# Splitting the weights of a two-layer attention kernel by pair of heads instead of by block of input channels

## The edit

Loads, stages and splits of the weights go by pair of heads, as four 128x384 parts each. A table (`WEIGHT_SETS`) gives for each set the layer, pair and slots in which its four parts are split; pair 1 of layer 0 is split in the opening, between maxima. Layer 1's weights are loaded and split through all pairs of layer 0 and the first pair of layer 1. The projection gets its own stage (`proj_in`) that holds two of its four tiles, and is split in pair 2 of each layer. To make room, `row_max` shrinks to 8 columns that lie ahead of the identity matrix, and the transpose reads 128 columns from there.

```diff
@@ -51,14 +51,16 @@
 LAST_SUM_SLOTS = {29: (0,), 30: (1,), 31: (2, 3)}
-REST_WEIGHT_ACTS = {9: 1, 10: 2, 12: 3}
-REST_WEIGHT_SLOTS = {0: 1, 1: 2, 2: 3}
+OPEN_WEIGHT_ACTS = {8: 0, 9: 1, 10: 2, 12: 3}
+OPEN_WEIGHT_MAXIMA = {1: 0, 3: 1, 5: 2, 7: 3}
 X_SUM_PAIR = 3
...
 X_SQUARE_SLOTS = {13: 0, 17: 1, 21: 2, 25: 3}
-PROJ_WEIGHT_PAIR = 1
-PROJ_WEIGHT_SLOTS = {20: 0, 22: 1, 24: 2, 26: 3}
-QKV_WEIGHT_SLOTS = {6: 0, 7: 1, 16: 2, 20: 3}
+QKV, PROJ = "qkv", "proj"
+WEIGHT_SETS = (((0, 0), (QKV, 0, 2), (18, 20, 22, 24)), ((0, 1), (QKV, 0, 3), (3, 5, 7, 9)),
+               ((0, 1), (QKV, 1, 0), (20, 22, 24, 26)), ((0, 2), (PROJ, 0), (4, 6, 22, 24)),
+               ((0, 2), (QKV, 1, 1), (8, 10, 18, 20)), ((0, 3), (QKV, 1, 2), (7, 9, 11, 13)),
+               ((1, 0), (QKV, 1, 3), (18, 20, 22, 24)), ((1, 2), (PROJ, 1), (4, 6, 22, 24)))
@@ -193,7 +195,9 @@
-    W_PAIR0, W_REST, W_PROJ0, W_QKV1, W_PROJ1 = range(0, 5 * CT, CT)
+    WEIGHTS = {(*at, t): (name, k) for at, name, slots in WEIGHT_SETS for k, t in enumerate(slots)}
+    in_time = [((QKV, 0, p), k) for p in range(2) for k in range(CT)] + [WEIGHTS[at] for at in sorted(WEIGHTS)]
+    W_DONE = {it: n + 1 for n, it in enumerate(in_time)}
@@ -208,7 +212,8 @@
         w_lo = sb("w_lo", [P, CT, 4 * C], F16)
-        w_in = sb("w_in", [P, 2, 3 * C], F32)
+        w_in = sb("w_in", [P, 2, CT, PW], F32)
+        proj_in = sb("proj_in", [P, CT // 2, C], F32)
@@ -236,7 +241,8 @@
         squares = p_lo[:, :, :, :].rearrange("p b (t c) n -> p (b t) (c n)", c=N // COLS)
-        ident = sb("ident", [P, P], F32)
+        rows_ident = sb("rows_ident", [P, MT + P], F32)
+        row_max, ident, full_rows = rows_ident[:, 0:MT], rows_ident[:, MT:MT + P], rows_ident[:, 0:P]
         group_mean = sb("group_mean", [P, P], F32)
@@ -272,7 +277,8 @@
         w_loaded = [sem(f"w_loaded{k}") for k in range(CT)]
-        rest_loaded = [sem(f"rest_loaded{k}") for k in range(CT)]
+        pair_loaded = [sem(f"pair_loaded{p}") for p in range(1, PAIRS)]
+        next_loaded = [sem(f"next_loaded{n}") for n in range(2)]
         proj_loaded, params_loaded = sem("proj_loaded"), sem("params_loaded")
@@ -322,13 +328,15 @@
-        def stage(k):
-            if k < 2:
-                return w_in[:, k, :]
-            return y[:, :, :].rearrange("p a n -> p (a n)")[:, (k - 2) * 3 * C:(k - 1) * 3 * C]
-        proj_stage = w_in[:, :, :].rearrange("p a n -> p (a n)")[:, 0:CT * C].rearrange("p (k n) -> p k n", k=CT)
+        def stage(L, p):
+            if L or p < 2:
+                return w_in[:, p % 2, :, :]
+            return y[:, :, :].rearrange("p a n -> p (a n)")[:, (p - 2) * CT * PW:(p - 1) * CT * PW]\
+                .rearrange("p (k n) -> p k n", k=CT)
+        def pair_cols(p):
+            return slice(p * PW, (p + 1) * PW)
@@ -345,6 +353,12 @@
             return {0: (x_low, k + 1), 1: (x_low, CT + 1 + k // 2) if k in (0, CT - 1) else (x_low_pool, k)}[L]
+        def weight_parts(name, k, w):
+            if name[0] == PROJ:
+                return w[:, k, 3 * C:4 * C], proj_in[:, k % 2, :]
+            return w[:, k, pair_cols(name[2])], stage(*name[1:])[:, k, :]
@@ -379,38 +393,50 @@
+            def load_proj(L, part):
+                if part or L:
+                    sp.wait_ge(w_low, W_DONE[(PROJ, L if part else L - 1), 1 if part else CT - 1])
+                k = 2 * part
+                sp.dma_start(proj_in[:, :, :], w_proj[L][k * P:(k + 2) * P, :].rearrange("(k p) n -> p k n", p=P))\
+                    .then_inc(proj_loaded, 16)
+            def load_next(p, before):
+                sp.wait_ge(w_low, W_DONE[before, CT - 1])
+                sp.dma_start(stage(1, p), w_qkv[1][:, pair_cols(p)].rearrange("(k p) n -> p k n", p=P))\
+                    .then_inc(next_loaded[p % 2], 16)
             def attend(L):
...
                             copy_q(L, p + 1, h)
-                    if L == 0 and p == PAIRS - 1:
-                        for k in range(2, CT):
-                            sp.wait_ge(w_low, W_QKV1 + k - 1)
-                            sp.dma_start(w_in[:, k - 2, :], w_qkv[1][k * P:(k + 1) * P, :]).then_inc(w_loaded[k], 16)
                     place_shift(L, p, 1)
...
                             copy_k(L, p + 1, h)
-                    if p == 0:
-                        sp.wait_ge(w_low, (W_REST, W_QKV1)[L] + CT)
-                        sp.dma_start(proj_stage, w_proj[L].rearrange("(k p) n -> p k n", p=P)).then_inc(proj_loaded, 16)
-                    if L == 0 and p == 2:
-                        sp.wait_ge(w_low, W_PROJ0 + CT)
-                        for k in range(2):
-                            sp.dma_start(w_in[:, k, :], w_qkv[1][k * P:(k + 1) * P, :]).then_inc(w_loaded[k], 16)
+                    if L == 0 and p == 0:
+                        load_next(0, (QKV, 0, 0))
+                        load_next(1, (QKV, 0, 1))
+                    if L == 0 and p > 1:
+                        load_next(p, (QKV, 1, p - 2))
+                    if L == 1 and p == 0:
+                        load_proj(1, 0)
+                    if p == 2:
+                        load_proj(L, 1)
                     if p < PAIRS - 1:
...
             for k in range(CT):
-                sp.dma_start(stage(k)[:, 0:PW], w_qkv[0][k * P:(k + 1) * P, 0:PW]).then_inc(w_loaded[k], 16)
+                sp.dma_start(stage(0, 0)[:, k, :], w_qkv[0][k * P:(k + 1) * P, pair_cols(0)]).then_inc(w_loaded[k], 16)
                 sp.dma_start(x_f32[:, k, :], x[k * P:(k + 1) * P, :]).then_inc(x_loaded[k], 16)
             sp.dma_start(params[:, :], params_dram).then_inc(params_loaded, 16)
-            for k in range(CT):
-                sp.dma_start(stage(k)[:, PW:3 * C], w_qkv[0][k * P:(k + 1) * P, PW:3 * C]).then_inc(rest_loaded[k], 16)
+            for p in range(1, PAIRS):
+                sp.dma_start(stage(0, p), w_qkv[0][:, pair_cols(p)].rearrange("(k p) n -> p k n", p=P))\
+                    .then_inc(pair_loaded[p - 1], 16)
+            load_proj(0, 0)
             open_layer(0)
@@ -777,17 +804,24 @@
         def _(act):
-            def weights_high(n, target, source):
+            def weights_high(name, k):
+                target, source = weight_parts(name, k, w_hi)
                 act.activation(target, source, ACT.Copy, scale=WEIGHT_SCALE).then_inc(w_high, 1)
-            def rest_weights(k):
-                act.wait_ge(rest_loaded[k], 16)
-                weights_high(W_REST + k, w_hi[:, k, PW:3 * C], stage(k)[:, PW:3 * C])
+            def later_weights(name, k):
+                if name[0] == PROJ:
+                    act.wait_ge(proj_loaded, 16 * (2 * name[1] + k // 2 + 1))
+                elif name[1] == 0:
+                    act.wait_ge(pair_loaded[name[2] - 1], 16)
+                else:
+                    act.wait_ge(next_loaded[name[2] % 2], 16 * (name[2] // 2 + 1))
+                    act.wait_ge(g_made, INDEX[("v", 0, name[2], 1)] + 1)
+                weights_high(name, k)
...
                 for n, (what, it, *h) in enumerate(open_acts):
-                    if L == 0 and n in REST_WEIGHT_ACTS:
-                        rest_weights(REST_WEIGHT_ACTS[n])
+                    if L == 0 and n in OPEN_WEIGHT_ACTS:
+                        later_weights((QKV, 0, 1), OPEN_WEIGHT_ACTS[n])
                     act.wait_ge(open_made, L * len(OPEN_MADE) + OPEN_MADE[it] + 1)
@@ -849,15 +883,8 @@
                             evict(of_layer(L, it))
-                        if p == PROJ_WEIGHT_PAIR and t in PROJ_WEIGHT_SLOTS:
-                            k = PROJ_WEIGHT_SLOTS[t]
-                            act.wait_ge(proj_loaded, 16 * (L + 1))
-                            weights_high((W_PROJ0, W_PROJ1)[L] + k, w_hi[:, k, 3 * C:4 * C], proj_stage[:, k, :])
-                        if L == 0 and p == PAIRS - 1 and t in QKV_WEIGHT_SLOTS:
-                            k = QKV_WEIGHT_SLOTS[t]
-                            act.wait_ge(w_loaded[k], 32)
-                            act.wait_ge(g_made, INDEX[("v", 0, PAIRS - 1, 1)] + 1)
-                            weights_high(W_QKV1 + k, w_hi[:, k, 0:3 * C], w_in[:, k % 2, :])
+                        if (L, p, t) in WEIGHTS:
+                            later_weights(*WEIGHTS[L, p, t])
                         if L == 0 and p == X_SUM_PAIR and t in X_SQUARE_SLOTS:
@@ -885,11 +912,10 @@
                 act.wait_ge(w_loaded[k], 16)
-                weights_high(W_PAIR0 + k, w_hi[:, k, 0:PW], stage(k)[:, 0:PW])
+                weights_high((QKV, 0, 0), k)
                 act.wait_ge(x_loaded[k], 16)
...
             act.wait_ge(const_ready, 1)
-            rest_weights(0)
             open_layer(0)
@@ -910,8 +936,10 @@
         def _(dve):
-            def weights_low(n, target, high, source):
-                dve.wait_ge(w_high, n + 1)
+            def weights_low(name, k):
+                high, source = weight_parts(name, k, w_hi)
+                target, _ = weight_parts(name, k, w_lo)
```

(33 more changed lines are left out.)

## What the kernel has to compute

```python
# layer 0
qkv = jnp.einsum('oc,bcn->bon', w_qkv, xf)
attn = jnp.einsum('bhdn,bhdm->bhnm', q, k) * scale
attn = jax.nn.softmax(attn, axis=-1)
out = jnp.einsum('bhnm,bhdm->bhdn', attn, v)
out = jnp.einsum('oc,bcn->bon', w_proj, out)
return group_norm(out) * gamma + beta + x
# layer 1
h = group_norm(x, norm_w, norm_b)
qkv = conv1x1(h, qkv_w, qkv_b)
attn = jax.nn.softmax(jnp.einsum('bhci,bhcj->bhij', q, k) * scale, axis=-1)
h = jnp.einsum('bhij,bhcj->bhci', attn, v)
return x + conv1x1(h, proj_w, proj_b)
```

## Where the time went without the edit

| what | before |
|---|---|
| time, median of 3 (lowest to highest) | 540.23 us (538.61 to 576.66) |
| the profiled execution's own time | 538.69 us |
| its span (slowest core; all cores 532.0 to 537.2) | 537.2 us |
| TensorE matmul busy | 471.1 us (88%) |
| VectorE busy | 333.6 us (62%) |
| ScalarE busy | 381.4 us (71%) |
| GpSimd busy | 313.9 us (58%) |
| chain that ended last: TensorE, VectorE, ScalarE | 64%, 10%, 9% |
| 16 weight low parts out of `w_in` (VectorE), busy | 27.0 us |

### Profiler output for the unedited kernel

The page is one execution under the profiler, slowest core; times in us unless marked ns, Lnnn a source line. Parts: engine busy times, 40 slices in busy tenths (PEclk is TensorE's granted clock), DMA queues, the critical chain, the costliest instruction groups (busy, mean ns, idle before and its releaser), DMA issues.

```text
span 537.2 us, 14240 instructions; the slowest of 8 cores (532.0 to 537.2 us)
## 1 busy us (share of the span) xinstructions
PE 471.1 (88%) x5272; PEld 275.5 (51%) x5272; DVE 333.6 (62%) x542; ACT 381.4 (71%) x685; POOL 313.9 (58%) x171
## 2 busy tenths in 40 slices
PE   3877999999899998899617999999998999999995
PEld 1342466556655665556302533665566555655561
DVE  3685765577767747461658667655777568473235
ACT  4763678789778888698433666787896779878760
POOL 7453467747765785556353544677477466876640
PEclk9997999999999999899966999999998999999999
DMA  7500030000000400300000100300000000000004
GB/s 232 179 22 1 21 99 1 4 21 22 2 2 21 139 2 6 115 2 1 1 1 0 42 1 21 100 3 2 21 23 2 1 21 23 3 2 1 2 2 157
DMA packets 7539, 17.74 MB, mean 33 GB/s; under 512 B 1328, under 2 KB 1840, under 8 KB 7472
## 3 DMA queue, kind: packets, MB, share of 16 engines
q1 hardware_dynamic: 7472, 16.83, 10.5%
HBM read 10.50 MB, written 2.10 MB: 23 GB/s over the span
## 4 chain that ended last, share of the span: by engine, by line
PE 64%; issue 11%; DVE 10%; ACT 9%; POOL 4%; DMA 0%; DVEq 0%; ACTq 0%; POOLq 0%; SPq 0%
PE g_bank L555 23%; PE m_bank L573 9%; PE s_bank L609 8%; PE s_bank L610 8%; PE o_bank L628 4%; PE o_bank L629 4%; PE o_bank L630 4%; DVE maxes L963 4%; ACT p_hi L840 3%; ACT p_f L839 3%; PE s_bank L693 1%; PE o_bank L663 1%; DVE w_lo L915 1%; DVE o_lo L948 1%; ACT o_hi L824 1%
## 5 line engine op out<-in xcount | busy, mean ns | idle before, releaser
L459 POOL TENSOR_TENSOR p_lo<-p_f,p_hi 128x1024 f16<-128x1024 f32 x126 | 271.3, 2154 | 164.5 <-ACT p_hi L840 164.1
L963 DVE TENSOR_REDUCE maxes<-m_bank 128x1 f32<-128x512 f32 x256 | 170.8, 688 | 71.0 <-PE m_bank L573 69.0
L839 ACT ACTIVATE p_f<-s_bank 128x512 f32<-128x512 f32 x256 | 155.0, 605 | 84.4 <-PE s_bank L610 81.8
L840 ACT ACTIVATE p_hi<-s_bank 128x512 f16<-128x512 f32 x256 | 154.8, 605 | 0.0
L609 PE MATMUL s_bank<-q_a,k_a 128*128 128x512 f16 x256 | 97.9, 383 | 7.8 <-ACT p_hi L840 5.0
L628 PE MATMUL o_bank<-v,p_hi 128*128 128x65 f16 x960 | 100.6, 195 | 0.7 <-DVE o_pair L984 0.6
L629 PE MATMUL o_bank<-v,p_hi 128*128 128x64 f16 x960 | 100.7, 194 | 0.0
L630 PE MATMUL o_bank<-v,p_lo 128*128 128x65 f16 x960 | 100.3, 194 | 0.0
L610 PE MATMUL s_bank<-q_b,k_b 128*128 128x512 f16 x256 | 97.6, 381 | 0.0
L573 PE MATMUL m_bank<-k_a,q_a 128*128 128x512 f16 (+1 forms) x256 | 89.6, 379 | 9.0 <-DVE maxes L963 4.6
L628 PEld LDWEIGHTS o_bank<-v,p_hi 128*128 128x128 f16 x960 | 89.2, 98 | 8.9 <-issue 1.3
(11 more groups left out here) (145 smaller groups left out, 672.1 us busy)
## 6 DMA issues: line engine op xcount, KB each, us to landing
w_in<-w_qkv SPq DMA_DIRECT2D x4, 768.0 KB, 4.4
x_f<-x SPq DMA_DIRECT2D x4, 512.0 KB, 7.5
k_b<-k_a SPq DMA_DIRECT2D x16, 128.0 KB, 2.3
q_a<-q_a SPq DMA_DIRECT2D x16, 128.0 KB, 2.3
w_in<-w_proj SPq DMA_DIRECT2D x2, 1024.0 KB, 6.1
out<-y SPq DMA_DIRECT2D x8, 256.0 KB, 2.4
w_in<-w_qkv SPq DMA_DIRECT2D x2, 576.0 KB, 12.0
y<-w_qkv SPq DMA_DIRECT2D x2, 576.0 KB, 13.7
```

Source lines behind the costliest of these rows:

```text
L459: pool.tensor_tensor(p_lo[:, u % 2, mt:mt + 2, :], p_f32[:, j % RING, :].rearrange("p (t n) -> p t n", t=2), p_hi[:, u % 2, mt:mt + 2, :], ...
L839: act.activation(p_f32[:, j % RING, half_cols(T % 2)], s[:, :], ACT.Exp, scale=EXP_SCALE)
L840: act.activation(p_hi[:, u % 2, T % MT, :], s[:, :], ACT.Exp, scale=EXP_SCALE).then_inc(p_made, 1)
L963: dve.tensor_reduce(maxes[:, h, mh, nt:nt + 1], m[:, :], AX.X, ALU.max).then_inc(max_read, 1)
```

## On the chip

Run time went down by 1.5%.

| | before | after |
|---|---|---|
| time, median | 539.48 us | 531.75 us |
| ratio, 95% interval | | 0.9854, 0.9837 to 0.9871 |
| span of the profiled execution, slowest core | 537.2 us (core 3) | 530.2 us (core 4) |
| median of the cores' spans | 534.5 us | 529.0 us |
| TensorE busy, VectorE busy, ScalarE busy | 471.1, 333.6, 381.4 us | 466.2, 338.0, 383.5 us |

What follows compares the result with a forecast made beforehand. TensorE was taken to bound the kernel, 88% of the span, except where VectorE holds it up. The terms 8.3 + 0.9 + 2.4 - 2.0 = 9.6 us off about 539 gave 529.5 us, between 526 and 534.5.

Steps and rivals of the forecast that it cites:

- The wait in the first slots: Opening of layer 0: VectorE's 128x1152 weight tiles among its maxima delay TensorE's next pair; the change frees all 8.3 us.
- sit in gaps of the maxima: Opening of layer 0: only pair 1's 128x384 parts are left there, in gaps of VectorE's maxima, with no cost counted.
- The tile ahead of the opening: The 1152 tile just before the first low parts goes too: about 0.9 us gained.
- The last pair of layer 0: VectorE's two 1536 tiles before the shift lose 3.6 us; four 384 parts stay, so 2.4 us come back.
- The parts spread over the pairs: Some 20 parts in stretches that had none cost 0.1 us apiece by delaying an exponential or maximum: 2.0 us lost.
- The smaller rows of the loads: Weight loads with smaller rows, 1.5 KB, cost nothing unless pair 1 comes late.
- strongest opponent: 20 parts delay exponentials and shift chains 0.6 us each, 12 us against 11.6 freed: 539.5 us; within 2% had chance 0.47.

## Afterwards

### Why the prediction was nearly right

The measured 531.75 us lies inside the forecast range of 526 to 534.5 us, 2.2 us above its likeliest case of 529.5. The main cause of the outcome is where the low parts of pair 1's weights stand in VectorE's order. Before, the last ones stood in slots 1 and 2 of the first pair, where GpSimd had begun to subtract exponentials, and TensorE's first product of pair 1 waited 5.41 us for them and then ran at the lower clock. After, they stand in the opening, before those subtractions. With this placement alone undone in the changed kernel, the time went from 531.75 back to 538.07 us (ratio 0.9985 to before), 6.3 of the 7.7 us gained. The forecast's sum was 8.3 + 0.9 + 2.4 - 2.0 = 9.6 us; term by term, by the starts of the score tiles, median over the cores:

- **The wait in the first slots, 8.3 us: the size was right, the reason only in part.** Layer 0 had 8.3 us to lose against layer 1, and all 8.3 came back by slot 5. The forecast placed the 128x1152 tiles "in the opening" and gave their width as the reason; the three that made the wait stand behind it, in slots 0 to 2 of the first pair. With those tiles cut to 128x384 in their old place only 2.7 us came back, with two narrow tiles at 2.26 and 1.87 us; with the full 1152 columns moved into the opening all 8.3 came back (the opening grew by 2.4 us for it), and each tile took 1.34 to 1.35 us on core 3, where the last of them had taken 2.67 in the old place. So it is the place that made the wait: there each tile's own time delays a product, and two of the three were blocked by GpSimd on top. By the durations, 2.65 of the 5.41 us of waiting were blocking (2.68 and 2.67 us against 1.35 unblocked), the rest the tiles' own work. The forecast got the full 8.3 us because the change also moves the parts, which it mentions only in passing ("sit in gaps of the maxima"); the width that it named as the reason is worth 2.7 of them.
- **The tile ahead of the opening, 0.9 us: gained and given back.** VectorE's first maximum starts at 20.74 us instead of 21.57 (median over the cores), 0.8 us earlier. But the four 384 parts that the forecast put into gaps of the maxima for nothing cost as much: the first shift rows come at 30.9 us against 30.8 before, and the first score tile at the same time as before. More than half of that is the first of the four. On core 4 it took 1.26 us, met by another subtraction of GpSimd, and VectorE had waited 1.28 us for its high part on ScalarE. From the first maximum to the shift rows VectorE needed 9.2 us before, 10.2 after, and 9.75 with only this first part left in the opening.
- **The last pair of layer 0, 2.4 us back: right on the median core, 2.0 us.** On core 3, from which the forecast's lines were read, it was 2.8 (its loss of 3.6 us against 0.8 on core 4 after the change), since there the second 1536 tile had been blocked by GpSimd and had taken 3.73 us.
- **The parts spread over the pairs, 2.0 us: this term was mis-sized; they cost 4.9 us net** (3.7 in layer 0 up to the end of its third pair, 1.2 in layer 1). The forecast priced about 20 parts alike, 0.1 us each. In fact most cost nothing, and four places cost about 2 us each: slot 24 of pair 0 and slot 10 of pair 2 in both layers; 2.7 us came back in layer 1's pair 1, where projection tiles had stood at such a place, and layer 0's pair 1 kept a loss of some 2.0 us, since its new set stands in the slots of the projection tiles. With the sets at the four places one slot earlier, all work kept, the kernel took 527.04 us and TensorE waited 0.17 us instead of 1.65 for a maximum in layer 1's pair 0. With all the later low parts cut to 8 columns it took 526.50 us, yet blocked tiles at the four places still took up to 1.96 us, against 0.16 alone, and the loss there stayed but for 0.4 to 0.6 us each.
- **The smaller rows of the loads, nothing: right as far as seen.** On core 4 ScalarE started pair 1's four high parts with no wait for their load.
- **The rest.** 0.5 us were gained between the layers and 0.3 lost at the end; why was not tried.

By these terms the median core gained 5.6 us and not 9.6. That the measured 7.7 came nearer to the forecast is in part luck. Before, the slowest core was 2.7 us behind the median core for a 1536 tile that GpSimd blocked (3.73 us where six cores took 1.75); after, the slowest is 1.2 behind. The forecast had no term for that. It leaves 0.7 us between the 7.0 by the spans of one execution and the 7.7 by the medians of several, which is no more than the executions of one kernel differ.

The forecast named as its strongest opponent that every moved part costs 0.6 us. The mean it feared was too high (4.9 us net over 20 parts), but the cost does lie in VectorE's order, and in a few tiles.

On the blocking the Trainium skill and the rows agree. The Trainium skill, "SBUF — State Buffer", section "Who interferes with whom", says that a VectorE instruction with two SBUF inputs contends with a GpSimd instruction that reads SBUF, and that issue order decides who blocks. The traces bear it out: the low part reads `w_in` and `w_hi`, the subtraction reads `p_f` and `p_hi`, and a low part of 8 columns took 0.16 us alone and 1.95 us behind GpSimd. Where VectorE's tile (0.69 us) started 0.01 us ahead, GpSimd's instruction took 2.67 us instead of 2.13. In one case the recorded starts don't tell who wins: with the wide tiles in the opening, a 1536 tile is recorded 0.01 us behind a GpSimd instruction on both core 3 and core 7, and VectorE took 1.75 us and GpSimd 3.75 on the one, VectorE 3.73 and GpSimd 2.13 on the other.

### What to carry to other kernels

- An instruction of VectorE with two inputs in SBUF, placed where GpSimd works, costs what is left of GpSimd's instruction and then nearly all of its own time: tiles of 8, 384, 1152 and 1536 columns all waited. Cutting it smaller saves its own time only, and more pieces can meet GpSimd more often: behind the opening 8 or 9 of 15 low parts were blocked before, 13 of 32 after. Put it where GpSimd idles, and not ahead of a tile for which TensorE waits.
- When a wait ends at the last of several tiles, ask of each tile why it takes as long as it does, and compare its duration with the same form elsewhere in the trace: 2.67 us against 1.35 for 1152 columns was in the trace before the change and told of GpSimd.
- Price moved work place by place, not by a mean: of 32 spread parts, those at four places made nearly all of the added cost, and one slot's distance saved 4.7 us of 532.

### What the runs showed that was not expected

- The time for which a VectorE instruction is blocked is recorded as part of its duration, so it counts as busy: the four parts of one pair count as 5.8 us of VectorE where four that meet nobody take 2.2. VectorE's busy time rose from 333.6 to 338.0 us; 3.3 of these 4.4 us are time for which low parts behind the opening were blocked (13.4 us before on core 3, 16.7 after on core 4, over the durations of unblocked tiles).
- The same place can give two times on cores that run the same program. With the wide tiles in the opening, the second 1536 tile in the last pair of layer 0 took 1.75 us on core 3 and 3.73 us on core 7 of one execution; in the kernel before it took 1.75 us on six cores and 3.72 to 3.73 on two. So cores with the same program and the same waits drift apart by some us, and the slowest sets the metric.
- With the wide tiles in the opening, the granted clock in the 10 us behind it was 1.00 on five cores and 0.50 to 0.53 on three in that execution, worth 13 of 49 matmuls between core 3 and core 7. What decides it was not tried.
